# Mixture of experts in one block: one-hot slot tables and accumulating stores

## The edit

The three blocks become one, without loops in the code. Logits are formed transposed, 4 matmuls per 512 tokens, and turned back. Tokens are ranked in five groups (8, 8, 8, 4 and 4 tiles). For each of the 64 (tile, choice) pairs GpSimd builds a one-hot matrix of the slot's low digit and VectorE one of its high digit times token number and weight; their product, accumulated on TensorE, is the table of tokens and weights by slot. The residual is first copied to the output in DRAM; each output tile of 128 slots then gets bias and weight on VectorE and is added to the output by an indirect accumulating DMA. Each such DMA waits for the one before it. Empty slots of an expert's last tile are aimed at tokens that no other row of the tile has, with weight zero (`find_fillers`, `fillers`, not shown). On TensorE the transposes of the next chunk stand between the output tiles. The low parts of the second weights move from GpSimd to VectorE.

```diff
-        route(nc, h_in, router_w, router_b, gate, consts, spill["tokens"], token_of, slot_of, weight)
-        experts(nc, h_in, w1, w2, b1, b2, consts["ident"], token_of, spill["expert_out"])
-        combine(nc, spill["expert_out"], x_in, x_out, slot_of, weight)
...
+        GROUPS = [(0, 8), (8, 8), (16, 8), (24, 4), (28, 4)]
+        last_batch = [(a + m) // ST - 1 for a, m in GROUPS]
+        group_of = [min(u for u in range(len(GROUPS)) if last_batch[u] >= b) for b in range(B)]
+        rank_step = []
+        for b in last_batch:
+            rank_step.append(max(b + 3, rank_step[-1] + 2 if rank_step else 0))
...
+            for i in range(4):
+                load_h(i)
+            for dst, src in ((ident, consts["ident"]), (rw, router_w), (rb, router_b), (gate_col, gate),
+                             (token, consts["token"]), (iota, consts["iota"])):
+                sp.dma_start(dst[:], src).then_inc(s_const, 16)
+            sp.dma_start(before[:], consts["before"]).then_inc(s_b1, 16)
+            sp.dma_start(b1_all[:], b1).then_inc(s_b1, 16)
+            for i in range(4, 12):
+                load_h(i)
+            sp.dma_start(raw1[:], w1[0]).then_inc(s_raw1, 16)
+            sp.dma_start(b2_row[:], b2[0:1, :].to_broadcast([P, D])).then_inc(s_b2, 16)
+            for i in range(12, NT):
+                load_h(i)
+            sp.wait_ge(s_sum, B)
+            sp.dma_start(raw2[:], w2[0]).then_inc(s_raw2, 16)
+            for b in range(B):
+                sp.dma_start(x_out[b], x_in[b]).then_inc(s_copy, 16)
+            for e in range(1, E_N):
+                sp.wait_ge(s_w1_lo, e)
+                sp.dma_start(raw1[:], w1[e]).then_inc(s_raw1, 16)
+                sp.wait_ge(s_w2_lo, 2 * e)
+                sp.dma_start(raw2[:], w2[e]).then_inc(s_raw2, 16)
+                sp.wait_ge(s_sum_out, e * CE * CT)
+                sp.dma_start(b2_row[:], b2[e:e + 1, :].to_broadcast([P, D])).then_inc(s_b2, 16)
+            for s in range(CT):
+                sp.wait_ge(s_add[s], CHUNKS * 16)
...
+            def w1_low(e):
                 pool.wait_ge(s_w1_hi, e + 1)
                 pool.tensor_tensor(w1_lo[:], raw1[:], f32(w1_hi[:]), ALU.subtract).then_inc(s_w1_lo, 1)
+            def gather(n):
+                for s in range(CT):
+                    if n >= 2:
+                        pool.wait_ge(s_xpt, turned_out(n - 2, s) + 1)
+                    pool.indirect_dma_start(x[:, n % 2, s, :], None, rows_h,
+                                            bass.IndirectOffsetOnAxis(slot_token_i[:, n * CT + s:n * CT + s + 1], 0)
+                                            ).then_inc(s_x[n % 2][s], 16)
+            def add(j):
+                if j == 0:
+                    pool.wait_ge(s_target, 1)
+                    pool.wait_ge(s_copy, B * 16)
+                else:
+                    pool.wait_ge(*added(j - 1))
+                pool.wait_ge(s_out, j + 1)
+                pool.indirect_dma_start(rows_out, bass.IndirectOffsetOnAxis(target_i[:, j:j + 1], 0),
+                                        out[:, j % CT, :], None, compute_op=ALU.add).then_inc(s_add[j % CT], 16)
+            pool.wait_ge(s_const, NCONST)
+            for u, (a, m) in enumerate(GROUPS):
+                pool.wait_ge(s_place, u + 1)
+                for q in range(a * TOP, (a + m) * TOP):
+                    if q >= NL:
+                        pool.wait_ge(s_pair, q - NL + 1)
+                    pool.tensor_scalar(one_low[:, q % NL, :], iota[:, 0:P], low[:, q // TOP, q % TOP:q % TOP + 1], None,
+                                       ALU.is_equal).then_inc(s_one_low, 1)
+                if u == 0:
+                    w1_low(0)
+            pool.wait_ge(s_slot_i, 1)
+            gather(0)
+            pool.wait_ge(s_other_ready, 1)
+            for n in range(2 * E_N):
+                t, e = n % 2, n // 2
+                pool.wait_ge(s_pair, PAIRS)
+                if n >= NL:
+                    pool.wait_ge(s_fill, n - NL + 1)
+                pool.tensor_scalar(one_low[:, n % NL, :], iota[:, 0:P], other_rank[:, t, e:e + 1], None,
+                                   ALU.is_equal).then_inc(s_fill_low, 1)
+            for n in range(CHUNKS):
+                e, c = n // CE, n % CE
+                if n + 1 < CHUNKS:
+                    gather(n + 1)
+                if c == CE - 1 and e + 1 < E_N:
+                    w1_low(e + 1)
+                for s in range(CT):
+                    add(n * CT + s)
...
+            def w1_high(e):
+                act.wait_ge(s_raw1, (e + 1) * 16)
+                if e:
+                    act.wait_ge(s_ph, e * CE * FT)
+                act.activation(w1_hi[:], raw1[:], ACT.Copy).then_inc(s_w1_hi, 1)
+            def w2_high(e, half):
+                cut = slice(half * W2CUT, (half + 1) * W2CUT)
+                act.wait_ge(s_raw2, (e + 1) * 16)
+                if e:
+                    act.wait_ge(s_po, e * CE * CT)
+                act.activation(w2_hi[:, cut], raw2[:, cut], ACT.Copy).then_inc(s_w2_hi, 1)
...
+                    if f == 0 and n:
+                        act.wait_ge(s_po, n * CT)
+                    act.activation(g_hi[:, f, :], g[:, f % 2, :], ACT.Copy).then_inc(s_g_hi, 1)
+                    if c == 0 and f in (1, 3):
+                        w2_high(e, f // 2)
                 for s in range(CT):
+                    if n + 1 < CHUNKS:
+                        turned(n + 1, s)
+                    if s == 0 and c == CE - 1 and e + 1 < E_N:
+                        w1_high(e + 1)
...
+            def choose(u):
+                a, m = GROUPS[u]
+                cut = slice(a, a + m)
...
+                    ins = dve.tensor_tensor(run[:, t + 1, :], run[:, t, :], taken[:, t, :], ALU.add)
+                    if t + 1 < a + m:
+                        link(ins)
+                ins.then_inc(s_taken, 1)
...
+            def find_place(u):
+                a, m = GROUPS[u]
+                cut = slice(a, a + m)
+                dve.wait_ge(s_rank, u + 1)
+                for k in range(TOP):
+                    ins = dve.tensor_tensor(spent[:, cut, k, :], hot[:, cut, k, :], pr[:, cut, :], ALU.mult)
+                link(ins)
+                link(dve.tensor_reduce(rank[:, cut, :], spent[:, cut, :, :], AX.X, ALU.add))
+                link(dve.tensor_scalar(kept[:, cut, :], rank[:, cut, :], float(CAP), None, ALU.is_lt))
+                link(dve.tensor_scalar(place_i[:, cut, :], rank[:, cut, :], 1.0 / P, (P - 1) / (2.0 * P), ALU.mult, ALU.subtract))
+                link(dve.tensor_copy(place[:, cut, :], place_i[:, cut, :]))
+                link(dve.scalar_tensor_tensor(low[:, cut, :], place[:, cut, :], float(-P), rank[:, cut, :], ALU.mult, ALU.add))
+                link(dve.scalar_tensor_tensor(high[:, cut, :], top_e[:, cut, :], float(TE), place[:, cut, :], ALU.mult, ALU.add))
+                dve.scalar_tensor_tensor(high[:, cut, :], kept[:, cut, :], float(P), high[:, cut, :], ALU.mult,
+                                         ALU.add).then_inc(s_place, 1)
+                dve.wait_ge(s_place, u + 1)
+            def one_hot_high(q):
+                t, k = q // TOP, q % TOP
+                if q >= NL:
+                    dve.wait_ge(s_pair, q - NL + 1)
+                for v, value in enumerate((token[:, t:t + 1], weight[:, t, k:k + 1])):
+                    ins = dve.tensor_scalar(one_high[:, q % NL, v, :], iota[:, P:P + NE], high[:, t, k:k + 1], value,
+                                            ALU.is_equal, ALU.mult)
+                ins.then_inc(s_one_high, 1)
...
+            def w2_low(e, half):
+                cut = slice(half * W2CUT, (half + 1) * W2CUT)
+                dve.wait_ge(s_w2_hi, 2 * e + half + 1)
+                dve.tensor_tensor(w2_lo[:, cut], raw2[:, cut], f32(w2_hi[:, cut]), ALU.subtract).then_inc(s_w2_lo, 1)
...
+            def take_out(n, s):
+                j = n * CT + s
+                dve.wait_ge(s_po, j + 1)
+                if s == 0 and n % CE == 0:
+                    dve.wait_ge(s_b2, (n // CE + 1) * 16)
+                if j >= CT:
+                    dve.wait_ge(*added(j - CT))
+                dve.tensor_tensor(out[:, s, :], po[:, j % 2, :], b2_row[:], ALU.add).then_inc(s_sum_out, 1)
+                dve.wait_ge(s_sum_out, j + 1)
+                dve.tensor_scalar(out[:, s, :], out[:, s, :], slot_weight[:, j:j + 1], None, ALU.mult).then_inc(s_out, 1)
...
+            for u, (a, m) in enumerate(GROUPS):
+                choose(u)
+                find_place(u)
+                for q in range(a * TOP, (a + m) * TOP):
+                    one_hot_high(q)
+            dve.wait_ge(s_pair, PAIRS)
+            dve.tensor_copy(slot_token_i[:], pw[:, 0:NE]).then_inc(s_slot_i, 1)
+            dve.tensor_copy(slot_token[:], pw[:, 0:NE]).then_inc(s_slot, 1)
+            dve.tensor_copy(slot_weight[:], pw[:, NE:2 * NE]).then_inc(s_slot, 1)
+            dve.wait_ge(s_slot, 2)
+            find_fillers()
```

(243 more changed lines are left out.)

517 lines of the change are left out of this document (154 added, 363 removed).

## What the kernel has to compute

```python
logits = xf @ router_w + router_b
topk_p, topk_i = top_k(softmax(logits), 2)
topk_p = topk_p / clip(topk_p.sum(-1), 1e-9)
slot = expert * cap + rank_within_expert        # kept if rank < cap = 1280
buf[slot] = xf[token]                           # (8, 1280, 512)
h = gelu(einsum('ecd,edf->ecf', buf, w1) + b1)
eo = einsum('ecf,efd->ecd', h, w2) + b2
out[token] += eo[slot] * weight                 # zeros where not kept
x = x + tanh(g_ffn[1]) * out
```

## The kernel as it stood

| | us |
|---|---|
| time, median of 3 (range) | 4422.93 (4422.6 to 4431.57) |
| the profiled execution's own time | 4432.17 |
| its span | 4430.4 |
| mean granted TensorE clock | 0.899 |
| busy: PE / DVE / ACT / POOL | 3676.4 / 2340.9 / 1578.6 / 1641.8 |

### One profiled run, no edit

How to read it: one execution, slowest core, us unless ns; L and a number is a source line. 1 busy time by engine, 2 the same in 40 slices (tenths; PEclk the granted TensorE clock), 3 DMA queues, 4 the chain that set the end, 5 groups by cost and what they waited for, 6 DMA issues and landing times. The chain is left out here.

```text
span 4430.4 us, 53000 instructions
## 1 busy us (share of the span) xinstructions
PE 3676.4 (83%) x18745; PEld 2591.4 (58%) x18745; DVE 2340.9 (53%) x4145; ACT 1578.6 (36%) x2589; POOL 1641.8 (37%) x1400
## 2 busy tenths in 40 slices
PE   6999999984999970897799999997339999999980
PEld 3444444433888750785455555555338888888870
DVE  5666676654556879666566666662112222222224
ACT  2444444431235757212233433342022232233310
POOL 2666656662116917002243343331341112222205
PEclk8999999987999985998799999996569999999995
DMA  3333333322556735643233333333012122112218
GB/s 120 86 105 100 101 101 104 84 73 99 178 183 201 243 124 196 213 159 127 77 94 103 103 99 102 100 92 114 19 66 87 62 88 88 53 61 88 88 36 303
DMA packets 241185, 500.47 MB, mean 113 GB/s; under 512 B 45376, under 2 KB 64016, under 8 KB 235856
## 3 DMA queue, kind: packets, MB, share of 16 engines
q1 hardware_dynamic: 213184, 408.41, 30.0%
q10 hardware_dynamic: 13824, 50.34, 2.8%
q0 software_dynamic: 13968, 39.11, 2.7%
HBM read 264.27 MB, written 132.23 MB: 89 GB/s over the span
## 5 line engine op out<-in xcount | busy, mean ns | idle before, releaser
L417 ACT ACTIVATE a_probs<-a_pst 128x512 f32<-128x512 f32 (+3 forms) x1024 | 462.4, 503 | 995.4 <-PE a_pst L936 508.9
L673 DVE TENSOR_REDUCE a_negmax<-a_pa 128x2 f32<-128x1024 f32 x256 | 313.7, 1226 | 255.2 <-PE a_pa L919 254.6
L936 PE MATMUL a_pst<-a_q_stack,a_k_stack 97*128 97x512 f32 (+3 forms) x1024 | 376.3, 430 | 33.9 <-issue 18.6
L548 POOL TENSOR_TENSOR a_acc<-a_acc,a_probs 128x512 f32<-128x512 f32 x256 | 321.3, 1287 | 147.5 <-ACT a_probs L417 147.5
L670 DVE CUSTOM_DVE_ANT_0 a_pa<-a_pa,a_mask_row 128x384 f32<-128x384 f32 (+2 forms) x512 | 225.3, 482 | 272.2 <-PE a_pa L919 271.9
L936 PEld LDWEIGHTS a_pst<-a_q_stack,a_k_stack 97*128 97x128 f32 x1024 | 184.1, 194 | 266.1 <-ACT a_probs L417 164.3
L2338 DVE TENSOR_TENSOR e_g_lo<-e_g,e_g_hi 128x640 fp32r<-128x640 f32 x128 | 149.1, 1174 | 343.7 <-ACT e_g_hi L2305 343.7
L2372 PE MATMUL e_ph<-e_xt_hi,e_w_hi 128*128 128x320 f32 x1024 | 317.1, 310 | 14.7 <-POOL e_w_lo L2273 14.7
L2372 PE MATMUL e_ph<-e_xt_hi,e_w_lo 128*128 128x320 f32 x1024 | 316.9, 309 | 0.0
L2372 PE MATMUL e_ph<-e_xt_lo,e_w_hi 128*128 128x320 f32 x1024 | 316.9, 309 | 0.0
L1895 PE MATMUL b_pd<-m_up_hi,b_p_hi 128*128 128x512 f32 x384 | 150.2, 391 | 156.9 <-DVE b_p_lo L1841 156.9
(11 more groups left out here) (261 smaller groups left out, 9126.9 us busy)
## 6 DMA issues: line engine op xcount, KB each, us to landing
b_raw<-up_raw SPq DMA_DIRECT2D x96, 512.0 KB, 4.2
a_q_stack<-a_qk_hi SPq DMA_DIRECT2D x512, 64.0 KB, 2.0
a_k_stack<-a_qk_hi SPq DMA_DIRECT2D x512, 64.0 KB, 2.0
e_raw<-in_w SPq DMA_DIRECT2D x16, 2048.0 KB, 12.4
gate_raw<-f_out ACTq DMA_DIRECT2D x48, 512.0 KB, 2.6
f_work<-gate_raw SPq DMA_DIRECT2D x96, 256.0 KB, 4.5
up_raw<-f_out ACTq DMA_DIRECT2D x48, 512.0 KB, 4.4
expert_out<-e_out SPq DMA_DIRECT2D x16, 1280.0 KB, 5.9
```

The lines of the kernel that those rows point to most:

```text
L417: act.activation(probs[:, k % 2, j, 0:(q1 - q0) * P], pst[:, n % NS, q0 * P:q1 * P], ACT.Exp, scale=SCALE).then_inc(s_exp, 1)
L548: pool.tensor_tensor(acc[:, j, :], probs[:, 0, j, :] if k == 1 else acc[:, j, :], probs[:, k % 2, j, :], ALU.add).then_inc(s_add_p, 1)
L673: dve.tensor_reduce(negmax[:, j:j + 2, q:q + 1], pa[:], AX.X, ALU.max).then_inc(s_max, 1)
L936: mm = pe.matmul(out[:, q0 * P:q1 * P], k_stack[0:NR, y % 2, j, k * P:(k + 1) * P], q_stack[0:NR, y % 2, j, q0 * P:q1 * P], start=True, st ...
```

## Expected

It took the slot lookup as mostly latency, the experts as bound by TensorE and the combining stage by DMA (86% share). Sum: 4423 - 70 - 40 - 105 = 4208 us, range 4160 to 4285.

## On the chip

The edit saved 6.4% of the run time.

| | before | after |
|---|---|---|
| time, median of 4 (range), us | 4426.92 (4422.6 to 4431.57) | 4143.16 (4138.86 to 4145.88) |
| ratio to before, 95% interval | | 0.9358 (0.9342 to 0.9374) |
| span of the profiled execution, us | 4430.4 | 4144.1 |
| mean granted TensorE clock | 0.899 | 0.933 |

The kernel is 6.4% faster. The timelines of TensorE split the span at four marks: the end of attention (ScalarE's last `a_h_new`), the start of the first hidden matmul (the first product of the experts), the start of the last output matmul (their second product), and the end. The stages follow one another, so their differences add up.

A forecast was written before the change was run, and what follows sets the result against it.

The forecast's parts named there:

- minus 70 for routing: Stage between attention and experts, slot lookup by one-hot products instead of index scatters: 170 us instead of 242.
- minus 40 for the experts: Experts: interleaved transposes remove most of TensorE's 46.4 us wait for the low part of the transposed tokens.
- minus 105 for the end: Combining stage's 118 us go; one bias and weight pass and the last accumulating scatter stay, about 13 us.
- logits: Routing on TensorE: logits with the token axis moving need about 28 us, against 55.5 before.
- pair products: Routing on TensorE: 64 products take about 32 us, by the router's 217 ns a piece at the 0.50 clock.
- the transposes of the tokens: Routing on TensorE: these stay as before, at 34 us.
- the slot tables: Routing: with ranks, the last two groups' VectorE chains and 128 small one-hot products they come at about 135 us.
- the gather with the first transposes: End of routing: the gather, beside an 8 MB copy, and the first transposes add 35 us.
- the chain of 80 scatters: Experts, GpSimd's order: slower if each takes over 17 us, against 12.8 per tile, about 4460 us; chance of slower 0.04.
- The move of the second weights' low parts to VectorE: Experts: estimated 3 us each on VectorE, which is a quarter busy there, so nothing.

## Review

### Why the forecast came close on two stages and was far too small on the third

The forecast was 4208 us with a range of 4160 to 4285; the kernel took 4143.16 us, where the kernel before takes 4426.92. The forecast was added up from minus 70 for routing, minus 40 for the experts and minus 105 for the end. Measured, these were minus 77, minus 98 and minus 107: the three stages together make the kernel 6.4% faster, and the experts make the error.

- **Routing, forecast minus 70: near, in part by luck.** One-hot tables on the core instead of 64 index scatters through DRAM took the stage from 248.1 to 170.9 us. Two of its parts held, logits with 30.2 us for 28 and pair products with 33.4 for 32. Others missed in both directions: the transposes of the tokens took 22.8 us where 34 were kept, the slot tables stood 147 us behind attention and not 135, and the gather with the first transposes took 24 us and not 35.
- **The end, forecast minus 105: right.** The combining stage of 118.3 us became 11.0 us: one bias and weight pass and one accumulating scatter that lands in 4.8 us. The forecast feared the chain of 80 scatters, each waiting for the one before. Within a chunk they started 4.9 to 12.1 us apart, and TensorE had no wait in the experts from 3230 to 4130 us. The price that the forecast put on this case was also added up wrongly: 17 us for each of the 80 tiles where 12.8 stand would be 336 us more, about 4584 us and not 4460, and the change would have turned out slower from about 15 us a tile.
- **Experts, forecast minus 40, measured minus 98: this step failed, and is the main cause of the error.** It took the 46.4 us that the list of waits gives for VectorE's low part of the transposed tokens as all that the new order could give. With only two pieces of order changed in the old kernel, transposes between the output tiles and ScalarE's copy of the next first weights behind the first of them, the experts lost 84.8 us and the kernel took 4345.38 us, ratio 0.9791 to the kernel before. So the order on TensorE and ScalarE alone gives 85 of the 98 us, nearly twice what the waits are.
- **What the list of waits left out.** It counts idle time, and the idle time also cost clock. In the old kernel the granted clock fell from 1.00 to 0.50 for 3.4 to 6.8 us in every chunk, around the 6.5 us in which TensorE alternated between short transposes and waits; the four transposes behind a wait took 1.11 us, and the first output matmuls started 0.43 us apart instead of 0.23. With the waits partly filled by useless matmuls, and the order as it was, the clock stayed at 1.00 and the experts took 25.5 us less, though TensorE did more. By this run about a quarter of the 98 us is the clock's. An estimate of the 84.8 us from these runs: 46.4 are the listed waits; 16.5 are the output matmuls, 463.8 us before and 447.3 with the clock at 1.00; 21.4 are the transposes, which took 57.2 us beside the listed waits and 35.8 where they were spread out. The Trainium skill, "TensorE: Matmul & The Clock Gate", Part 1, says that the array's clock is gated by how busy it has recently been, between 1.2 and 2.4 GHz; the runs agree, as the filling changed how busy TensorE was and the clock with it, from 0.96 to 1.00 over the same 973 us.
- **The price that the forecast didn't see in the new order.** The transposes between the output tiles alone gained almost nothing (4425.9 us, ratio 0.9976): the copy of the next first weights stood behind all transposed tiles, and TensorE waited 63.6 us in 7 places for GpSimd's low part of them. The gain needs the second move, which the change makes too: ScalarE copies these weights behind the first transposed tile.
- **Terms that were missing altogether.** The second weights moved in SBUF, because tensors ahead of them went away. Moved by 32 bytes in the changed kernel, back to the place modulo 64 bytes that the program gave them before, they made the output matmuls 396 instead of 389 ns long in the median and the experts 8.8 us longer. Some 4 us are left. Of these 2.3 are the transposes for a chunk that doesn't exist, which the old loop made and the new code doesn't: they stand in the last chunk, whose output stretch is 29.7 us long with them and 27.8 without. The other 2.0 us, 0.14 in each of the other 15 chunks, stay open.
- **The move of the second weights' low parts to VectorE, put at nothing: right as a cost, incomplete as a reading.** The forecast read from VectorE's busy share of a quarter that they would cost nothing there, and TensorE had no wait for them. Each took 2.3 us, where 3 was estimated. But the new order needs this move: with them back on GpSimd they came too late behind its gathers and scatters at 6 of the 7 changes of expert (14.4 us of waits), the clock fell to 0.50 behind these, the experts took 28.4 us more in the profiled execution, and the kernel took 4168.78 us instead of 4146.73. GpSimd's queue, and not only VectorE's load, had to be looked at.

### What to carry to other kernels

Where TensorE waits again and again for a microsecond or two between short matmuls, the list of waits can be far below what removing them gives (here 46 us listed, 85 gained): look at the granted clock in the same stretch and at the spacing of the matmuls behind it. Before work is spread out to hide a wait, follow who stands behind that work in each engine's order, since the next wait comes from there. An engine that takes over indirect DMAs has less room for other work than its busy share says, because it also waits in order.

### What the runs showed of the hardware

- A VectorE instruction can stand still as long as GpSimd's elementwise work lasts. In the changed kernel's routing, a VectorE product of two SBUF tiles, 64 columns wide, took 8.38 us, and its end fell together with that of GpSimd's low part of the first weights (VectorE and GpSimd, the same stretch):

```profile
3111.57 8.38 DVE L2268 TENSOR_TENSOR e_out<-e_out,e_row 128x64 f32<-128x64 f32 x1
...
3111.07 8.80 POOL L2121 TENSOR_TENSOR e_w_lo<-e_raw,e_w_hi 128x4096 fp32r<-128x4096 f32 x1
```

  An 8-column copy did the same in the run with the transposes spread out (8.23 us beside 8.81 us), while VectorE's sum of a PSUM and an SBUF tile, which began together with GpSimd's instruction there, kept its 0.69 us. The Trainium skill, "GPSIMD Engine Reference", says that GpSimd shares its SBUF interfaces with VectorE and names as contending VectorE's instructions with two SBUF inputs and those in a two-port mode. The first case here has two SBUF inputs; that the copy ran in such a mode, no run here shows. In the changed kernel this put 8.4 us on the chain that leads to the slot tables.
- The moving operand's place counts: with the second weights moved by 32 bytes (by the tensors' sizes in the program, to 32 bytes past a multiple of 64) a matmul of 512 fp32r columns took 396 ns instead of 389. In the last chunk, which has no transposes between its matmuls, its output stretch of 120 matmuls grew from 27.0 to 27.8 us, or from about 227 to 233 ns from start to start.
- An accumulating scatter of 128 rows of 2 KB landed in 4.8 us (median of 80), where the plain gather of such rows took 3.9 us in the same kernel. Beside a load of 2 MB of weights it was slower: with the low parts on GpSimd, a scatter that went out 0.3 us after such a load kept the next one waiting for 9.46 us, where one without such a load did so for 3.44.
